# Two-layer graph attention, 16 graphs: the key maximum spread by TensorE instead of GpSimd, gathers into four buffers, and a new order on every engine

**Trace summary.** How to read it: one execution, slowest core, us unless ns; L and a number is a source line. 1 busy time by engine, 2 the same in 40 slices (tenths; PEclk the granted TensorE clock), 3 DMA queues, 4 the chain that set the end, 5 groups by cost and what they waited for, 6 DMA issues and landing times.

```text
span 2679.5 us, 32150 instructions
## 1 busy us (share of the span) xinstructions
PE 2230.0 (83%) x9424; PEld 1630.7 (61%) x9424; DVE 1383.4 (52%) x2783; ACT 1346.9 (50%) x2172; POOL 606.8 (23%) x815
## 2 busy tenths in 40 slices
PE   4778898887979989797997879799788987979664
PEld 3456575665747566574756657476574756658353
DVE  5236473554626356563635647265563635656345
ACT  2343654645455464645546364465545546464533
POOL 1221312122131312313132231302213121231300
PEclk6889999998989989898998989899898998999877
DMA  4252614326251442625245261432625144262410
GB/s 145 102 165 79 201 49 156 110 99 193 75 169 71 139 151 94 192 79 160 76 127 168 86 196 64 150 101 98 192 75 182 64 136 149 94 193 79 146 62 24
DMA packets 210683, 327.61 MB, mean 122 GB/s; under 512 B 35602, under 2 KB 118290, under 8 KB 210580
## 3 DMA queue, kind: packets, MB, share of 16 engines
q1 hardware_dynamic: 177812, 225.69, 26.1%
q0 software_dynamic: 32768, 100.88, 11.2%
HBM read 175.31 MB, written 151.20 MB: 122 GB/s over the span
## 4 chain that ended last, share of the span: by engine, by line
PE 54%; DMA 24%; issue 10%; DVE 6%; SPq 2%; POOL 2%; ACT 2%; POOLq 0%; DVEq 0%; ACTq 0%
DMA got<-sums,split_i 13%; PE ps L646 8%; PE ps L651 5%; PE ps L715 5%; PE ps L668 4%; PE ps L627 4%; PE ps L625 4%; PE ps L626 4%; DMA h_sorted<-sorted_rows 4%; PE ps L679 3%; DMA sums<-s_out 3%; PE ps L705 2%; DMA sorted_rows<-hrow,rank_i 2%; DMA out_dram<-y 2%; PE ps L588 2%
## 5 line engine op out<-in xcount | busy, mean ns | idle before, releaser
L715 PE MATMUL ps<-h,p 128*128 128x259 f32 x2048 | 467.0, 386 | 8.0 <-ACT p L844 5.0
L715 PEld LDWEIGHTS ps<-h,p 128*128 128x128 f32 x2048 | 391.5, 192 | 92.9 <-issue 28.8
L646 PE MATMUL ps<-h_sorted,steps 128*128 128x512 f32 x512 | 290.3, 677 | 111.6 <-POOL steps L510 109.5
L1058 DVE SCALAR_TENSOR_TENSOR p<-alpha,key_rest,beta 128x512 f32<-128x512 f32 x256 | 186.8, 746 | 315.3 <-PE ps L715 303.3
L798 ACT ACTIVATE s_out<-ps 128x512 f32<-128x512 f32 x256 | 152.0, 594 | 314.3 <-PE ps L651 171.2
L668 PE MATMUL ps<-post,w_sb 128*128 128x256 f32 x1024 | 242.1, 385 | 22.2 <-DVE post L1019 22.2
L492 POOL DMA_INDIRECT sorted_rows<-hrow,rank_i x128 | 154.0, 1203 | 458.0 <-DVE rank_i L989 346.5
L646 PEld LDWEIGHTS ps<-h_sorted,steps 128*128 128x128 f32 x512 | 103.5, 216 | 245.6 <-POOL steps L510 136.3
L510 POOL TENSOR_SCALAR steps<-tri,e_key 128x128 f32<-128x128 f32 x256 | 114.2, 449 | 604.0 <-PE ps L646 307.9
L668 PEld LDWEIGHTS ps<-post,w_sb 128*128 128x128 f32 x1024 | 192.0, 192 | 54.4 <-DVE post L1019 29.7
L651 PE MATMUL ps<-s_out,ident 128*128 128x512 f32 x448 | 218.2, 592 | 0.0
(11 more groups left out here) (142 smaller groups left out, 3837.3 us busy)
## 6 DMA issues: line engine op xcount, KB each, us to landing
sums<-s_out SPq DMA_DIRECT2D x256, 256.0 KB, 3.1
h_sorted<-sorted_rows SPq DMA_DIRECT2D x64, 513.0 KB, 6.2
act_rows<-act_f SPq DMA_DIRECT2D x128, 256.0 KB, 2.4
resid<-act_rows SPq DMA_DIRECT2D x64, 512.0 KB, 6.9
x_in<-x_dram SPq DMA_DIRECT2D x32, 512.0 KB, 4.0
y<-x_dram SPq DMA_DIRECT2D x32, 512.0 KB, 4.0
out_dram<-y SPq DMA_DIRECT2D x32, 512.0 KB, 4.4
adj_in<-adj_dram SPq DMA_DIRECT2D x8, 512.0 KB, 3.4
```

The costliest lines, as they stand in the source:

```text
L646: pe.matmul(acc, steps[:, n % 4, :], h_sorted[:, k, 0:H], start=True, stop=(n < 2))\
L715: last = pe.matmul(ps[:, q, 0:H2 + 1], p[:, n % RING, block_of(q)], h2[:, j, 0:H2 + 1], start=(j == 0), stop=(j == NT - 1))
L1058: dve.scalar_tensor_tensor(p[:, n % RING, :], alpha[:, nodes(h)], key_rest[:, j:j + 1], beta[:, nodes(h)], ALU.add, ALU.max).then_inc(p_to ...
```

**Old kernel.**

| what | value |
|---|---|
| time, median of 3 runs | 2670.68 us (2670.05 to 2681.89) |
| the profiled execution: its own time, its span | 2681.2 us, 2679.5 us |
| busy: TensorE, VectorE, ScalarE, GpSimd | 2230.0 (83%), 1383.4 (52%), 1346.9 (50%), 606.8 us (23%) |
| mean granted TensorE clock | 0.916 |
| chain that ended last: TensorE, DMA, issue | 54%, 24%, 10% of the span |
| of it, the gathers `got<-sums,split_i` | 13% of the span |
| GpSimd's queue, `MODIFY_POOL_CONFIG` put down to the step matrices' line L510 | 30 instructions |

**Task.**

```python
def _gat(inp, adj_mask, W, a):              # one attention layer
    h = inp @ W
    f1, f2 = h @ a[:F, 0], h @ a[F:, 0]
    e = leaky_relu(f1[:, :, None] + f2[:, None, :], 0.2)
    if adj_mask is not None:
        e = where(adj_mask[None] > 0, e, NEG_INF)
    return elu(einsum('bij,bjf->bif', softmax(e, axis=2), h))

r1 = relu(x @ mlp1_w + mlp1_b)              # x: (16, 1024, 256) -> (16, 1024, 512)
o1 = elu(_gat(relu(r1), None, W_fc, a_fc)) + r1
r2 = relu(o1 @ mlp2_w + mlp2_b)             # (16, 1024, 256)
o2 = elu(_gat(relu(r2), adj, W_hand, a_hand)) + r2
out = layernorm(x + relu(o2))
```

**Change tried.**

- The key maximum: the GpSimd step `low2` goes. TensorE multiplies the column `low2`, broadcast along the free axis, by the identity (`lspr`), which puts all 128 values into every partition of a PSUM bank, and VectorE takes the maximum of that row in `k2b`.
- The gathers: `got` has four buffers with a semaphore each instead of two, the combined row is written back into `got` and `w_in` goes. A gather's buffer comes free with `max` of the row block four before, not with `comb` of the block two before.
- The order of all five lists is new: among others, the last three stores of sums go ahead of the output's store and the `y` load, `resd:0` and `resd:1` ahead of the last stores of sums, six `att2` steps behind the last `preC` instead of four, `den` into the same iteration, and `mlp1:1` to `mlp1:3` between the `tr` and `mlp2` steps.

```diff
 ORDER = {
     "Q": """
-        x:0:0 x:1:0 outd:0:2 y:1:2 act:0:0 resd:2:1 resd:3:1 act:1:0 act:2:0 act:3:0 act:4:0 act:5:0 hs:0:0 hs:1:0
...
-        act:7:0 outd:1:2 S:12:0 y:0:1 S:13:0 S:14:0 S:15:0 resd:0:0 resd:1:0
+        x:0:0 S:13:1 S:14:1 S:15:1 outd:0:2 y:1:2 x:1:0 resd:2:1 act:0:0 act:1:0 resd:3:1 act:2:0 act:3:0 act:4:0
...
+        dend:0:0 S:6:0 S:7:0 S:8:0 resd:0:0 S:9:0 resd:1:0 S:10:0 S:11:0 S:12:0
     "POOL": """
-        gath:5:1 gath:6:1 gath:7:1 rstd:1:2 low2:0:1 scat:0:0 scat:1:0 scat:2:0 scat:3:0 scat:4:0 scat:5:0 scat:6:0
+        gath:4:1 gath:5:1 gath:6:1 gath:7:1 scat:0:0 scat:1:0 scat:2:0 rstd:1:2 scat:3:0 scat:4:0 scat:5:0 scat:6:0
...
     "PE": """
-        preC:15:1 att2:12:2 att2:13:2 att2:14:2 att2:15:2 xt:0:0 mlp1:0:0 mlp1:1:0 tr:0:1 tr:1:1 mlp2:0:1 tr:2:1
-        tr:3:1 mlp2:1:1 h2:0:1 h2:1:1 mlp2:2:1 mlp2:3:1 tr:4:1 res:0:1 mlp1:2:0 mlp1:3:0 tr:5:1 h2:2:1 h2:3:1
...
-        mlp1:6:0 mlp1:7:0 krow:0:0 h:0:0 srow:0:1 krow:1:0 h:1:0 frow:0:0 res:1:1 h:2:0 res:2:1 h:3:0 h:4:0 res:3:1
+        preC:13:1 preT:15:1 preC:14:1 preC:15:1 att2:10:2 att2:11:2 att2:12:2 att2:13:2 att2:14:2 att2:15:2 xt:0:0
+        mlp1:0:0 tr:0:1 tr:1:1 mlp1:1:0 mlp2:0:1 mlp2:1:1 tr:2:1 tr:3:1 mlp1:2:0 h2:0:1 h2:1:1 mlp2:2:1 mlp2:3:1
...
+        mlp2:7:1 mlp1:4:0 h2:6:1 h2:7:1 mlp1:5:0 mlp1:6:0 lspr:0:1 res:1:1 mlp1:7:0 srow:0:1 krow:0:0 res:2:1
...
     "ACT": """
-        e22:1:2 sev:14:1 sev:15:1 part:4:2 part:5:2 low2e:2:2 e21:2:2 part:6:2 part:7:2 low:0:1 low:1:1 xthi:0:0
+        exp:7:2 part:4:2 part:5:2 part:6:2 part:7:2 low:0:1 low:1:1 xthi:0:0 ee:0:1 eee:0:1 scale:0:2 low:2:1
...
-        got = sb("got", [2, 2 * H], F32, 4)
-        w_in = sb("w_in", [4, H], F32, 4)
+        got = sb("got", [4, 2 * H], F32, 4)
+        elu1 = sb("elu1", [4, H], F32, 4)
         over.end = sb.end - 4 * H
         seen_junk = over("seen_junk", [N], U8, 1)
-        elu1 = sb("elu1", [4, H], F32, 4)
...
-                        wait(pool, w_ready1, T(8, n - 1, ahead))
+                        wait(pool, r_ready, T(8, n - 3, ahead))
                         pool.sem_inc(waited_pool)
                         pool.indirect_dma_start(
-                            got[:, n % 2, :], None, sums_dram,
-                            bass.IndirectOffsetOnAxis(ap=split_i[:, n:n + 1], axis=0)).then_inc(got_loaded[n % 2], 16)
-                    elif kind == "low2":
-                        wait(pool, low2_ready, T(1, 1, ahead))
-                        pool.sem_inc(waited_pool)
-                        pool.partition_all_reduce(low2_all[:], low2[:], P, ALL_MAX).then_inc(low2_shared, 1)
+                            got[:, n % 4, :], None, sums_dram,
+                            bass.IndirectOffsetOnAxis(ap=split_i[:, n:n + 1], axis=0)).then_inc(got_loaded[n % 4], 16)
...
+                    elif kind == "lspr":
+                        wait(pe, low2_ready, T(1, 1, ahead))
+                        pe.matmul(ps[:, 2, 0:P], low2[:].to_broadcast([P, P]), ident[:], start=True, stop=True)\
+                          .then_inc(low2_spread, 1)
...
+                        if n == 3:
+                            wait(act, seen_set, T(8, 0, ahead))
-                        act.activation(elu1[:, n % 4, :], w_in[:, n % 4, :], ACT.Relu, bias=ones[:, 0:1],
+                        act.activation(elu1[:, n % 4, :], got[:, n % 4, 0:H], ACT.Relu, bias=ones[:, 0:1],
                                        scale=neg_rden[:, n:n + 1]).then_inc(low_ready, 1)
...
-                        dve.scalar_tensor_tensor(w_in[:, n % 4, :], got[:, n % 2, H:2 * H], ratio[:, n:n + 1],
-                                                 got[:, n % 2, 0:H], ALU.mult, ALU.add).then_inc(w_ready1, 1)
+                        dve.scalar_tensor_tensor(got[:, n % 4, 0:H], got[:, n % 4, H:2 * H], ratio[:, n:n + 1],
+                                                 got[:, n % 4, 0:H], ALU.mult, ALU.add).then_inc(w_ready1, 1)
...
                     elif kind == "k2b":
-                        wait(dve, low2_shared, T(1, 1, ahead))
+                        wait(dve, low2_spread, T(1, 1, ahead))
+                        link(dve.tensor_reduce(low2_all[:], ps[:, 2, 0:P], AX.X, ALU.max))
                         dve.tensor_scalar(lift[:], low2_all[:], 1.0, None, ALU.add)
```

More of the change, by code:

```diff
@@ L13 @@
 AX = mybir.AxisListType
-ALL_MAX = bass.bass_isa.ReduceOp.max
 P = 128
@@ L27 @@
     "Q": """
-        x:0:0 x:1:0 outd:0:2 y:1:2 act:0:0 resd:2:1 resd:3:1 act:1:0 act:2:0 act:3:0 act:4:0 act:5:0 hs:0:0 hs:1:0
-        hs:2:0 hs:3:0 act:6:0 S:0:0 S:1:0 S:2:0 S:3:0 S:4:0 S:5:0 S:6:0 S:7:0 dend:0:0 S:8:0 S:9:0 S:10:0 S:11:0
-        act:7:0 outd:1:2 S:12:0 y:0:1 S:13:0 S:14:0 S:15:0 resd:0:0 resd:1:0
+        x:0:0 S:13:1 S:14:1 S:15:1 outd:0:2 y:1:2 x:1:0 resd:2:1 act:0:0 act:1:0 resd:3:1 act:2:0 act:3:0 act:4:0
+        act:5:0 act:6:0 hs:0:0 hs:1:0 hs:2:0 hs:3:0 outd:1:2 S:0:0 act:7:0 S:1:0 S:2:0 S:3:0 S:4:0 y:0:1 S:5:0
@@ L31 @@
+        dend:0:0 S:6:0 S:7:0 S:8:0 resd:0:0 S:9:0 resd:1:0 S:10:0 S:11:0 S:12:0
         """,
     "POOL": """
-        gden:2:1 gden:3:1 gden:4:1 gden:5:1 gden:6:1 gden:7:1 gath:0:1 gath:1:1 gath:2:1 rstd:0:2 gath:3:1 gath:4:1
-        gath:5:1 gath:6:1 gath:7:1 rstd:1:2 low2:0:1 scat:0:0 scat:1:0 scat:2:0 scat:3:0 scat:4:0 scat:5:0 scat:6:0
-        scat:7:0 T:0:0 T:1:0 T:2:0 T:3:0 T:4:0 T:5:0 T:6:0 T:7:0 T:8:0 T:9:0 cum:0:0 T:10:0 T:11:0 T:12:0 T:13:0
-        T:14:0 T:15:0 gden:0:0 gden:1:0
+        gden:2:1 gden:3:1 T:15:1 gden:4:1 gden:5:1 gden:6:1 gden:7:1 gath:0:1 gath:1:1 rstd:0:2 gath:2:1 gath:3:1
@@ L37 @@
+        gath:4:1 gath:5:1 gath:6:1 gath:7:1 scat:0:0 scat:1:0 scat:2:0 rstd:1:2 scat:3:0 scat:4:0 scat:5:0 scat:6:0
+        scat:7:0 T:0:0 T:1:0 T:2:0 T:3:0 T:4:0 cum:0:0 T:5:0 T:6:0 T:7:0 T:8:0 T:9:0 T:10:0 T:11:0 T:12:0 T:13:0
+        T:14:0 gden:0:0 gden:1:0
         """,
     "PE": """
-        preC:6:1 preC:7:1 att2:8:2 preT:8:1 att2:9:2 preT:9:1 att2:10:2 att2:11:2 preC:8:1 preT:10:1 preC:9:1
-        den:0:1 preT:11:1 preC:10:1 preT:12:1 preC:11:1 preT:13:1 preT:14:1 preC:12:1 preC:13:1 preT:15:1 preC:14:1
@@ L41 @@
-        preC:15:1 att2:12:2 att2:13:2 att2:14:2 att2:15:2 xt:0:0 mlp1:0:0 mlp1:1:0 tr:0:1 tr:1:1 mlp2:0:1 tr:2:1
-        tr:3:1 mlp2:1:1 h2:0:1 h2:1:1 mlp2:2:1 mlp2:3:1 tr:4:1 res:0:1 mlp1:2:0 mlp1:3:0 tr:5:1 h2:2:1 h2:3:1
-        mlp2:4:1 tr:6:1 mlp2:5:1 tr:7:1 xt:1:0 h2:4:1 h2:5:1 mlp2:6:1 mlp2:7:1 mlp1:4:0 h2:6:1 h2:7:1 mlp1:5:0
-        mlp1:6:0 mlp1:7:0 krow:0:0 h:0:0 srow:0:1 krow:1:0 h:1:0 frow:0:0 res:1:1 h:2:0 res:2:1 h:3:0 h:4:0 res:3:1
-        h:5:0 aspr:0:1 bspr:0:1 h:6:0 h:7:0 turn:0:0 att2:0:1 att2:1:1 att2:2:1 att2:3:1 att2:4:1 att2:5:1 att2:6:1
@@ L46 @@
-        att2:7:1 preT:0:0 preT:1:0 preT:2:0 preT:3:0 preT:4:0 preC:2:0 preC:3:0 preT:5:0 preC:4:0 preT:6:0 preC:5:0
-        preT:7:0
+        att2:9:2 preC:8:1 preC:9:1 preT:10:1 preT:11:1 preC:10:1 preT:12:1 preC:11:1 preT:13:1 preT:14:1 preC:12:1
+        preC:13:1 preT:15:1 preC:14:1 preC:15:1 att2:10:2 att2:11:2 att2:12:2 att2:13:2 att2:14:2 att2:15:2 xt:0:0
+        mlp1:0:0 tr:0:1 tr:1:1 mlp1:1:0 mlp2:0:1 mlp2:1:1 tr:2:1 tr:3:1 mlp1:2:0 h2:0:1 h2:1:1 mlp2:2:1 mlp2:3:1
+        mlp1:3:0 res:0:1 tr:4:1 tr:5:1 h2:2:1 h2:3:1 mlp2:4:1 mlp2:5:1 xt:1:0 tr:6:1 tr:7:1 h2:4:1 h2:5:1 mlp2:6:1
@@ L48 @@
+        mlp2:7:1 mlp1:4:0 h2:6:1 h2:7:1 mlp1:5:0 mlp1:6:0 lspr:0:1 res:1:1 mlp1:7:0 srow:0:1 krow:0:0 res:2:1
+        krow:1:0 h:0:0 frow:0:0 res:3:1 h:1:0 h:2:0 h:3:0 bspr:0:1 h:4:0 aspr:0:1 h:5:0 h:6:0 h:7:0 att2:0:1
+        turn:0:0 att2:1:1 att2:2:1 att2:3:1 att2:4:1 att2:5:1 att2:6:1 att2:7:1 preT:0:0 preT:1:0 preT:2:0 preT:3:0
+        preC:2:0 preC:3:0 preT:4:0 den:0:0 preT:5:0 preC:4:0 preC:5:0 preT:6:0 preT:7:0 preC:6:0 preT:8:0 preC:7:0
+        att2:8:1 preT:9:0
         """,
     "ACT": """
-        e22:1:2 sev:14:1 sev:15:1 part:4:2 part:5:2 low2e:2:2 e21:2:2 part:6:2 part:7:2 low:0:1 low:1:1 xthi:0:0
@@ new lines @@
+        low:3:1 ee:1:1 eee:1:1 low2e:2:2 relu:0:0 e21:2:2 relu2:0:1 relu2:1:1 e22:2:2 low:4:1 relu:1:0 low:5:1
+        low2e:3:2 ee:2:1 acthi:0:0 eee:2:1 relu2:2:1 acthi:1:0 h2c:0:1 relu2:3:1 low:6:1 low:7:1 ee:3:1 relu:2:0
+        relu:3:0 eee:3:1 acthi:2:0 h2c:1:1 relu2:4:1 relu2:5:1 e21:3:2 xthi:1:0 acthi:3:0 e22:3:2 h2c:2:1 relu2:6:1
+        relu2:7:1 relu:4:0 acthi:4:0 act2n:0:1 h2c:3:1 relu:5:0 acthi:5:0 relu:6:0 acthi:6:0 relu:7:0 acthi:7:0
+        act2n:1:1 act2n:2:1 krowc:0:0 krowc:1:0 frowc:0:0 hrow:0:0 hrow:1:0 hrow:2:0 hrow:3:0 bcopy:0:1 hrow:4:0
@@ L61 @@
+        acopy:0:1 hrow:5:0 act2n:3:1 exp:0:1 hrow:6:0 hrow:7:0 exp:1:1 sign:0:0 sign:1:0 exp:2:1 scale:1:2 exp:3:1
+        ekeys:0:0 sign:2:0 exp:4:1 part:0:1 sev:0:0 sev:1:0 sign:3:0 sev:2:0 sev:3:0 sign:4:0 part:1:1 denc:0:0
+        sev:4:0 part:2:1 sign:5:0 sev:5:0 sign:6:0 part:3:1 sev:6:0 low2e:0:1 e21:0:1 exp:5:1 sev:7:0 sign:7:0
+        bexp:0:0 sev:8:0 sev:9:0 sev:10:0 sev:11:0 low2e:1:1 e22:0:1 sev:12:0 exp:6:1 sev:13:0 sev:14:0 e21:1:1
+        e22:1:1 sev:15:0
```

(33 more changed lines are left out.)

**Estimate beforehand.** TensorE was taken to set the period of 156 us a graph, standing still at the start of the prefix sums and in the gathers. 2670.7 - 112 - 64 + 16 = 2511, say 2510 us, range 2440 to 2590.

**Effect.** Faster: a run takes 11.9% less time than it did.

| what | before | after |
|---|---|---|
| time, median of 4 runs each, side by side | 2673.36 us | 2356.11 us (2352.49 to 2360.72) |
| ratio, 95% interval | | 0.881 (0.878 to 0.884) |
| span of the profiled execution | 2679.5 us | 2359.0 us |
| TensorE busy; mean granted clock | 2230.0 us (83%); 0.916 | 2160.9 us (92%); 0.948 |
| mean distance from graph to graph, first step matrix to first step matrix, second to last graph | 158.7 us | 138.5 us |

The kernel is 317 us faster. TensorE waits less, and its matmuls take 69 us less, although there are 32 more of them, which goes with the mean granted clock in the table: of the stretches in the earlier trace rows the two with idle TensorE ran at 0.74 and 0.82, the full one at 1.00, and there is less idle time now.

A forecast was written before the change was run, and what follows sets the result against it.

The forecast's parts named there:

- GpSimd's wait: At the step matrices, start of the prefix sums: wait for GpSimd's code change gone, with slow matmuls 112 us saved.
- I give gathers and order 4 us a graph, 64 us: In the gathers: resd and y loads moved to earlier, emptier stretches help; with the buffers, 64 us saved.
- the buffers: In the gathers: four can't halve them, DMA engines already 0.84 busy; waits of 131.9 us for att2 sums and xt_lo untouched.
- 1 us a graph lost, 16 us: At lspr and srow, on short ScalarE and VectorE chains where TensorE had no gap: 16 us lost.
- The rival: Denser preT and preC wait for evictions, key maximum holds up TensorE: 8 us a graph lost, about 2690 us; slower 0.04.
- 1.5 us a graph: Start of the prefix sums, clock 0.74: slow matmuls sped up, 1.5 us saved in each of 15 graphs, within the 112 us.

**Why the direction was right and the size far too small.**

The changed kernel took 2356.11 us against 2673.36 us, a ratio of 0.881; forecast were 2510 us, with 2440 us as the lower bound. The forecast added up to a gain of 160 us (112 from GpSimd, 64 from gathers and order, 16 lost at the key maximum); it is 317 us. Its main cause is the new order of the lists, and next to it GpSimd's share. With the key maximum alone the ratio was 0.949, 136 us of 2673; with key maximum and new order, but two gather buffers, it was 0.887, a further 165 us; the four buffers bring the last 17 us or so.

- **GpSimd's wait: right, and somewhat larger than said.** Forecast was that the step matrices wait about 6 us a graph because GpSimd's code is changed after `partition_all_reduce`, and that this and slow matmuls behind it cost 112 us. With only that instruction replaced, TensorE's wait for the matrices fell from 109.5 to 16.5 us, and a graph became 8.1 us shorter instead of the 7.5 us forecast. Left out was the last graph, in which no other graph's work covers the maximum itself: the part behind its step matrices became 11.7 us shorter, of which 7.7 us are TensorE's wait for the key row (8.5 us before, 0.8 us then). The instructions that change the code stand in the profile of the kernel before, two for each maximum and two more when ordinary work follows (the groups of both lines over the whole run, then those of the steady graph):

```profile
L534 POOLq MODIFY_POOL_CONFIG  x32: 11/11/16, 200.1 to 2580.4; - x32
```

```profile
L510 POOLq MODIFY_POOL_CONFIG  x30: 11/11/12, 253.6 to 2475.9; - x30
```

```profile
L510 POOLq MODIFY_POOL_CONFIG  x2: 12/12/12, 1203.4 to 1203.4; - x2
```

  They are 11 or 12 ns long each; the cost is in the "issue" behind them: in the steady graph they stand at 1203.4 us, right after the keys' exponentials, and the first step matrix starts at 1210.08 us, 6.7 us later. The Trainium skill (GPSIMD Engine Reference, section 2.1, Instruction dispatch) gives approximately 6 us for the first call to code that was just loaded, with no instruction of its own in the profile; this trace agrees, with those 6.7 us, in which it shows no other instruction of GpSimd.

- **"I give gathers and order 4 us a graph, 64 us": this is the step that failed.** Order and buffers gave 182 us, more than 11 us a graph. In the lists of before, the buffers were judged rightly: four of them changed nothing there (ratio 0.950 against 0.949). The order was given 4 us without being worked out. TensorE's waits that it could move were all on view: of xt (the transposes of the next graph's input) for the att2 sums and of mlp1, behind xt, for `xt_lo`, 131.9 us together, of which the forecast said only that the buffers don't touch them, and those of the transposes, `mlp2` and `h2` for their inputs (`elu`, `post` and `act_t`), 88 us together, which had no term. Between the kernel with the lists of before and everything else changed, and the changed kernel, the profiled spans differ by 192 us. Of these 49 us are the wait for the att2 sums (77.7 to 28.5 us), 71 us those for `elu`, `post` and `act_t` (87.9 to 16.8 us), 17 us that for `xt_lo` (77.6 to 60.2 us), and 39 us are faster matmuls (TensorE busy 2199.7 to 2160.9 us). As far as the runs show, these waits were set by what stood ahead in an in-order list:
  - xt waits until ScalarE has taken four att2 sums into a buffer of two halves, of which the step add:1, 3.5 us of VectorE, frees the second. In the order of before, it stood behind the reciprocal that waits for the end of att2. With that one step put back in the changed kernel it took 2436.88 us, 70 us more by the ratio: 41 us in xt's wait and 28 us in that for `xt_lo`. The second came because a step of GpSimd between two gathers (`rstd`) waits for the statistics of add:1, and `xt_lo` stands in VectorE's list behind rows of the later gather.
  - In the kernel before, the add was late for another reason too. VectorE waited 14.2 us for the load of `y` ahead of add:0, and the reciprocal came right behind that step, without a wait for TensorE:

```profile
1250.52 0.69 DVE L1077 SCALAR_TENSOR_TENSOR u<-u,e 128x512 f32<-128x512 f32 x1 [14.23 <-DMA y<-x_dram]
...
1253.91 0.15 DVE L1067 RECIPROCAL rsum<-ps 128x4 f32<-128x4 f32 x1
1253.97 0.66 DVE L1077 SCALAR_TENSOR_TENSOR u<-u,e 128x512 f32<-128x512 f32 x1
```

    In that graph the place of the reciprocal alone cost next to nothing; the 70 us were measured with `y` loaded early and more of att2 behind the last prefix sums. What each of these is worth in the kernel before was not run.
  - `xt_lo` follows `xt_hi`, which stands in ScalarE's list behind two elu steps that need gathered rows. So the gathers do set mlp1's start, by their first blocks. With two att2 steps moved back ahead of the last prefix sums, stores and gathers came later against xt, the wait for `xt_lo` grew from 60.2 to 105.8 us, and the kernel lost 40 us. In the new order, where `xt_lo` stands behind the third block, the number of buffers counts as well: with two the wait was 89.4 us.
  - mlp1 in blocks of two instead of single steps between the transposes and products cost 19 us, SyncE's old list 20 us. These two and the add, put back together, cost 117 us (0.044), as much as one at a time within the intervals.
  - That leaves about 0.010 of the time before, 26 us, of the order's gain, if the att2 steps add to the other three, which wasn't tried together. What carries it is open. The waits say where to look: with the three put back together TensorE waits 22.8 us for `elu` and 0.9 us for `act_t`, with all lists of before 48.9 and 17.9 us, and no step that was put back brings these back.

- **"1 us a graph lost, 16 us" at the key maximum: it didn't happen as a wait.** In the changed kernel TensorE waits 1.1 us for the maxima and 0.3 us for the key row, in all, against 8.5 us for the key row before. The 32 matmuls that spread the maxima take 6.3 us, 0.4 us a graph. The late stretch of the graph shown stayed full, 43.4 of 43.4 us.

- **The rival (denser prefix sums held up by ScalarE's evictions, 2690 us): it didn't happen.** The 31 us of prefix sums in the graph shown after have no gap on TensorE. Also, the graph read for the forecast, 156.0 us, is one of the short ones; the mean was 158.7 us, so 2.7 us a graph of irregular waits, for loads among others, were not in the sum.

**What to carry to other kernels.**

A wait in the profile names the instruction that ended it, not the reason why that came so late: before it is put down as fixed, look at what stands ahead of the releaser in its engine's list, and at what that waited for. One step of 3.5 us, placed behind a reciprocal that waits for TensorE, cost 70 us in 16 graphs of the changed kernel; two buffers instead of four cost 17 us. Two such reasons can stand behind one wait, here the place of a step and a late load: putting back both cost xt no more than the first alone (69.1 and 69.2 us). A rare special instruction on GpSimd should be priced by the first ordinary instruction behind it and the last graph's uncovered wait for it, not by its own 0.4 us.

**What the runs showed of the hardware that was not expected.**

TensorE's busy time fell by 69 us for the same work and 32 matmuls more, which is more than forecast. With the key maximum alone, the prefix sums' matmuls on the step matrices went from 290.3 to 257.2 us for the same 512 records, 2.1 us a graph, where 1.5 us a graph had been counted. In the kernel before, TensorE ran 1.4 us of the 7.4 us from 1203.0 us on; the granted clock of the next 2.6 us was 0.50, the lower of its two levels (1.2 GHz). In the changed kernel, where no idle time lies ahead of the prefix sums, it is 1.00 (2.4 GHz) through all 31 us of them.

One more fall of the clock, which the forecast didn't count, came without idle time. In the kernel before TensorE is busy all through 1344 to 1352 us, and behind the 16 short matmuls of the step `turn` (1344.44 us, 1.9 us in all) the granted clock was 0.50 from 1348 to 1350 us. In the changed kernel `turn` stands behind the first att2 step instead of ahead of it (1209.05 us), and the clock stays at 1.00 around it. That the new place is the reason was not tested by itself.
